# Where the causal mask of a state-space scan's decay factors is applied: in the bank of exponents on TensorE, or behind the exponential on GpSimd

## The diff under test

The matmul that puts the mask (0 or -1e30, tile negr) into each bank of exponents is left out, with its constant and its load. The four matmuls of the heads each start their quarter of the bank. A new step on GpSimd takes each finished half block of decay factors (four heads, 128x512 bf16), and writes 0 in place where the row is greater than the column; VectorE's product then waits for this step rather than for ScalarE's exponentials.

```diff
 # GpSimd's program
+                elif kind == "E":
+                    _, m, su, hb = s
+                    r = NSUB * m + su
+                    e.wait_ge(sem["eb"], 8 * r + 4 * hb + 4)
+                    lo = su * 1024 + hb * 512
+                    dec = eb[:, lo:lo + 512].rearrange("p (a b) -> p a b", a=4)
+                    e.affine_select(out=dec, in_=dec, pattern=[[0, 4], [1, 128]],
+                                    compare_op=ALU.is_ge, fill=0.0, base=0,
+                                    channel_multiplier=-1).then_inc(sem["ebm"], 1)
 # TensorE's program, step E
-                    e.matmul(pb[:], ident[:], bass.AP(negr, 0, [[128, 128], [0, 4], [1, 128]]),
-                             start=True, stop=False)
                     for hq in range(4):
                         h = hb * 4 + hq
                         mm = e.matmul(pb[:, hq * 128:(hq + 1) * 128],
                                       one_head(h),
                                       s3[:, su * SUB:(su + 1) * SUB],
-                                      start=False, stop=(hq == 3))
+                                      start=True, stop=True)
 # VectorE's program, step G
                     e.wait_ge(sem["pc"], NSMALL[s] + 1)
-                    e.wait_ge(sem["eb"], 8 * r + 4 * hb + 4)
+                    e.wait_ge(sem["ebm"], 2 * r + hb + 1)
```

More of the change, by code:

```diff
@@ L266, in build_program @@
     didentf = nc.dram_tensor("identf", [RW, 40], F32, kind="ExternalInput").ap()
-    dnegr = nc.dram_tensor("negr", [128, 128], BF16, kind="ExternalInput").ap()
     dsel = nc.dram_tensor("sel", [RW, HEADS], BF16, kind="ExternalInput").ap()
@@ L328, in build_program @@
         identf = ST("identfc", [RW, 40], F32)
-        negr = ST("negrc", [128, 128], BF16)
         sel = ST("selc", [RW, HEADS], BF16)
@@ L383, in ysl @@
             return t[:, off + c0:off + c0 + n]
-        NLOADS = 13
+        NLOADS = 12
         def sp_prog(e):
-            for out, in_ in ((ident, dident), (identf, didentf), (negr, dnegr),
-                             (sel, dsel), (selg, dselg), (cw, dcw), (cb, dcb),
+            for out, in_ in ((ident, dident), (identf, didentf), (sel, dsel), (selg, dselg), (cw, dcw), (cb, dcb),
                              (bdt, dbdt), (acol, dloga), (dcol, ddpar), (gnw, dgnw),
@@ L1262, in _consts @@
     identf = np.eye(RW, 40, dtype=np.float32)
-    negr = np.where(np.arange(128)[:, None] > np.arange(128)[None, :], -1e30, 0.0).astype(BF)
     sel = np.zeros((RW, HEADS), BF)
@@ L1272, in _consts @@
     half = (np.arange(128)[:, None] // 64 == np.arange(2)[None, :]).astype(np.float32)
-    return dict(ident=ident, identf=identf, negr=negr, sel=sel, selg=selg, half=half)
+    return dict(ident=ident, identf=identf, sel=sel, selg=selg, half=half)
 def _rows(a):
```

## The computation

```python
def step(state, inp):
    x_t, b_t, c_t, dt_t = inp
    decay = jnp.exp(dt_t * a)[..., None, None]
    b_bar = dt_t[..., None] * b_t
    state = decay * state + b_bar[..., None] * x_t[:, :, None, :]
    y_t = jnp.einsum('bhn,bhnp->bhp', c_t, state)
    return (state, y_t)
...
x = x + 0.5 * _L0_ffn_ref(_layernorm(x), weight)
x = x + _L0_attn_ref(_layernorm(x), ...)      # holds the scan, inner width 2048
x = x + 0.5 * _L0_ffn_ref(_layernorm(x), weight)
```

## Baseline

| | before |
|---|---|
| time, median of 3 | 3031.33 us (lowest 3029.93) |
| profiled execution: time | 3029.41 us |
| profiled execution: span of the slowest core | 3027.9 us (cores: 3020.3 to 3027.9) |
| TensorE (PE) busy | 2717.3 us, 90% of the span |
| VectorE (DVE) busy | 1995.5 us, 66% |
| ScalarE (ACT) busy | 1552.1 us, 51% |
| GpSimd (POOL) busy | 348.7 us, 12% |
| chain that ended last | PE 82%, DVE 6%, issue 5% |
| granted TensorE clock, mean | 0.979 |

### One profiled run, no edit

How to read it: one execution, slowest core, us unless ns; L and a number is a source line. 1 busy time by engine, 2 the same in 40 slices (tenths; PEclk the granted TensorE clock), 3 DMA queues, 4 the chain that set the end, 5 groups by cost and what they waited for, 6 DMA issues and landing times.

```text
span 3027.9 us, 54271 instructions; the slowest of 8 cores (3020.3 to 3027.9 us)
## 1 busy us (share of the span) xinstructions
PE 2717.3 (90%) x16264; PEld 1392.3 (46%) x16264; DVE 1995.5 (66%) x3475; ACT 1552.1 (51%) x2814; POOL 348.7 (12%) x841
## 2 busy tenths in 40 slices
PE   3299999999999999999999999999856999999998
PEld 1044544545454454545455454545433444444444
DVE  2166677777767777676767777676646656666664
ACT  2166566565656656565665656566442433433441
POOL 1001120111112010111201111120210000000000
PEclk9599999999999999999999999999988999999999
DMA  8824433333443334333343334433563435535531
GB/s 142 133 74 124 123 109 112 119 107 102 117 124 112 109 116 108 104 109 114 101 124 117 109 95 126 123 102 105 134 175 138 157 136 194 170 136 182 183 117 77
DMA packets 243744, 375.22 MB, mean 124 GB/s; under 512 B 143292, under 2 KB 176132, under 8 KB 233604
## 3 DMA queue, kind: packets, MB, share of 16 engines
q1 hardware_dynamic: 228388, 268.69, 27.2%
q0 software_dynamic: 15072, 103.06, 14.7%
HBM read 223.10 MB, written 155.19 MB: 125 GB/s over the span
## 4 chain that ended last, share of the span: by engine, by line
PE 82%; DVE 6%; issue 5%; another core or an unknown queue 4%; DMA 2%; ACT 1%; DVEq 0%; SPq 0%; ACTq 0%; POOL 0%; POOLq 0%
PE pb L602 29%; PE pb L624 14%; PE pb L637 14%; PE pb L651 14%; DVE mg L1134 3%; PE pb L660 3%; PE pb L613 2%; PE pb L731 2%; DVE S L1181 1%; DMA wr<-sp_wbc 1%; PE pb L735 1%; PE pb L691 1%; PE pb L687 1%; PE pb L701 0%
## 5 line engine op out<-in xcount | busy, mean ns | idle before, releaser
L1041 DVE SCALAR_TENSOR_TENSOR acc<-xp,cwc,acc 128x512 f32<-128x512 bf16 x768 | 572.9, 751 | 216.7 <-ACT acc L826 78.8
L602 PE MATMUL pb<-uF,wx 128*128 128x512 bf16 x2048 | 483.1, 382 | 61.7 <-ACT acc L826 59.5
L624 PE MATMUL pb<-xc,wr 128*128 128x512 bf16 x2048 | 461.0, 380 | 22.2 <-DMA wr<-sp_wbc 22.2
L602 PE MATMUL pb<-uF,wz 128*128 128x512 bf16 x2048 | 479.0, 379 | 0.0
L637 PE MATMUL pb<-wf,uF 128*128 128x512 bf16 x2048 | 468.3, 381 | 3.6 <-ACT uF L810 3.6
L602 PEld LDWEIGHTS pb<-uF,wx 128*128 128x128 bf16 x2048 | 201.3, 98 | 306.6 <-issue 68.2
L810 ACT ACTIVATE uF<-pb 128x1024 bf16<-128x1024 bf16 x192 | 185.2, 1017 | 304.5 <-PE pb L660 303.4
L602 PEld LDWEIGHTS pb<-uF,wz 128*128 128x128 bf16 x2048 | 200.6, 98 | 242.3 <-issue 1.1
L624 PEld LDWEIGHTS pb<-xc,wr 128*128 128x128 bf16 x2048 | 197.4, 98 | 247.0 <-issue 24.5
L637 PEld LDWEIGHTS pb<-wf,uF 128*128 128x128 bf16 x2048 | 195.3, 98 | 220.2 <-issue 9.0
L651 PE MATMUL pb<-wz,wx 128*128 128x512 bf16 x1024 | 228.2, 383 | 37.4 <-DVE wx L1223 26.0
(11 more groups left out here) (131 smaller groups left out, 3125.5 us busy)
## 6 DMA issues: line engine op xcount, KB each, us to landing
wr<-sp_wbc SPq DMA_DIRECT2D x128, 512.0 KB, 3.4
sp_z<-zst SPq DMA_DIRECT2D x128, 256.0 KB, 2.4
sp_xc<-xc SPq DMA_DIRECT2D x64, 512.0 KB, 3.3
sp_y<-xc SPq DMA_DIRECT2D x64, 512.0 KB, 4.0
xb<-x POOLq DMA_DIRECT2D x16, 1024.0 KB, 12.7
sp_x<-xb SPq DMA_DIRECT2D x16, 1024.0 KB, 3.9
wx<-sp_y POOLq DMA_DIRECT2D x8, 2048.0 KB, 11.3
wx<-sp_z POOLq DMA_DIRECT2D x8, 2048.0 KB, 19.1
```

The costliest lines, as they stand in the source:

```text
L602: mm = e.matmul(pb[:], w_[:, lo:lo + 128], uF[:, k * CH:(k + 1) * CH], start=(k == 0), stop=(k == KD - 1))
L624: mm = e.matmul(pb[:], wr[:, lo + k * 128:lo + (k + 1) * 128], xc[m % 2][:, k * CH:(k + 1) * CH], start=(k == 0), stop=(k == KI - 1))
L1041: e.scalar_tensor_tensor(out=acc[ot % 2][:], in0=xp[:, lo + k:lo + k + CH], scalar=cw[:, ot * 4 + k:ot * 4 + k + 1], in1=acc[ot % 2][:], o ...
```

## A guess before measuring

TensorE was taken to bound the kernel where the change acts: 128 mask matmuls at 0.22 us make 28 us, counted as 26 us without the last chunk, with nothing taken back by selects; 3005 us forecast, range 2995 to 3014.

## On the chip

The kernel now needs 0.8% less time.

The changed kernel takes 3006.92 us where the kernel before takes 3031.33 us: 24.4 us or 0.8% less, ratio 0.992 (95% interval 0.9896 to 0.9944). The ratios, and the times of the experiments, leave out executions in which a die ran at a lower granted clock.

A forecast was written before the change was run, and what follows sets the result against it.

The forecast's parts named there:

- The main cause: In a chunk's tail TensorE runs without a gap; removing the mask's matmul saves 0.22 us, eight times per chunk.
- fifteen chunks at the full eight slots, 26 us: Over the whole kernel: 128 matmuls at 0.22 us make 28 us, counted as 26 us without the last chunk.
- the last chunk itself gives nothing: In the last chunk ScalarE's exponentials set the pace; TensorE's four waits, 1.5 us in all, would grow.
- The price of the select: On GpSimd, eight selects per chunk at about 0.69 us, the nearest row's time, 5.5 us together.
- The slow-select rival: Selects of 6.9 us on GpSimd delay halos and projections some 24 us per chunk, near 3370 us; slower by over 2%: 0.04.
- The step on the select's slack: On GpSimd before the next projections' halo copies, a select could last about 3.8 us before anything waited.
- selects and VectorE slowing each other: Milder rival beside the selects: it hits an engine with 40% slack and stays within a few us; no separate chance.

## Review

### Why the prediction held in its mechanism, and which of its steps failed

**The main cause was right, and is shown.** The forecast was that in the tail of each chunk TensorE works without a gap, so that each mask matmul taken away shortens the kernel by its slot, 0.22 us, eight times a chunk. The measured chunk went from 132.08 to 130.35 us, which is 8 x 0.216. With the select kept and the matmul put back the kernel took 3030.31 us, the time before; with the matmul issued three times it took 3081.43 us, and each added matmul cost 22.5 us over thirteen ordinary chunks where the removed one gave 22.4. The gain is therefore the matmul's slot alone.

**The step of the sum that failed: fifteen chunks at the full eight slots, 26 us.** 3005 us was forecast and 3006.92 measured, a gain of 24.4 us. Only thirteen of the fifteen intervals from one chunk to the next gave their full slots, 22.4 us. The forecast took the other two for ordinary ones, though each holds a long wait of TensorE. At the boundary between a core's two sequences TensorE waits 4.5 us for group-norm sums, before and after the change alike, and the interval gave 0.8 us in place of 1.73. After the wait more cores ran at a lower granted clock: five of eight were at 0.89 over the next 15 us before the change, and one after it. Compared at an equal clock the interval did give its 1.7 us (138.6 to 136.9 us at 0.89, 139.9 to 138.2 us at 0.80). What decides how many cores run slower there stays open. The mask's matmul alone does not: with only the select added, and the same matmuls as before, six cores ran at 0.79 to 0.80 and the interval took 1.4 us longer. In the interval into the last chunk TensorE waits 12 to 23 us for weights from a DMA; its median was 145.3 us before and 145.8 us after, and no gain can be read in it. That the last chunk itself gives nothing held: its exponentials on ScalarE took 8.38 us with the mask's matmul and without it, and TensorE's waits for ScalarE there rose from 1.5 to 2.6 us. The rest of the difference lies in the first and the last stages, where the cores of one execution differ among themselves by several us; it was not taken apart. That the total still came within 1.6 us of the forecast gain is in part luck, since these stages alone vary by more.

**The price of the select, taken from a neighbour, held.** The nearest row, another 128x512 pass on GpSimd, was 0.69 us; the select took 0.634. The slow-select rival, 6.9 us each, is thereby ruled out. With the select left out altogether the ordinary chunks were as long as with it (1693.5 us for thirteen), so in these chunks it is free.

**The step on the select's slack failed.** The forecast gave a select 3.8 us, over five times the row, before anything waited, because it looked only at GpSimd's next duty, the halo copies. With five selects in place of one, 3.66 us a half block, the halo copies were indeed still in time, but an ordinary chunk grew by 0.39 us: VectorE's normalisation of the next chunk (ut) slowed from 544 to 757 ns under the running selects, and TensorE waits for it. The forecast had named this, selects and VectorE slowing each other, and put it at a few us; at five times the dose it is 5.1 us over thirteen chunks. At the change's own dose it is nothing, since the last select ends 0.39 us before that normalisation begins.

### What to carry to other kernels

Where the chain of waits shows an engine back to back and the window shows it busy for the whole stage, the worth of an instruction is its slot there (busy time divided by count, here 0.216 us), not its mean duration (0.379 us), and it counts only in the stages where that engine sets the pace. Here thirteen of the fifteen intervals between chunks gave it in full; look beforehand for the stretches in which the engine waits for something else. Work moved to an idle engine is free only as long as its time does not fall on an instruction of another engine that it slows down; look at what runs beside it, not only at what comes next on the idle engine.

### What the runs showed of the hardware

- A running GpSimd select slowed one kind of VectorE instruction and not others: the bf16 normalisation from SBUF to SBUF with per-row scalars went from 544 to 757 ns, while the sums that read PSUM (681 and 682 ns) and the batch-norm statistics (685 and 686 ns) did not move. The Trainium skill, GPSIMD Engine Reference, Specifications, says that GpSimd shares its SBUF interfaces with VectorE and that it contends with VectorE instructions in a 2-port mode or with two SBUF inputs. The trace agrees as far as it goes; which mode the normalisation ran in, no row shows.
- ScalarE's exponentials of 128x128 from PSUM, back to back, took 8.36 us for 32 with a per-row bias that changes from one to the next, and 5.55 us with a constant bias of 0. That is 88 ns more for each; the medians of one are 368 and 286 ns. The Trainium skill, ScalarE: Activation LUTs, What ACT_TABLE_LOAD costs, puts about 93 ns on each per-partition pointer operand such as this bias. The trace agrees within 11 ns.
- After an equal wait of 4.5 us the granted clock of TensorE in the next 15 us differed between the cores of one execution: in the kernel before it was 0.89 on five cores, where the interval around the wait took 138.6 to 138.7 us, and 0.80 on three, where it took 139.9 us. With the same matmuls and a select added on GpSimd, two cores had the higher clock and six the lower, and the median interval moved by 1.4 us, where the ordinary chunks repeat to 0.02 us.
